# A decoder kernel on eight cores: rewritten top-k and batch attention, a turned-round convolution, spaced row fetches, and expert weights read in place

## The chip, the cores and the metric

The kernel runs on eight cores of one Trainium2 chip, cores 0 to 3 on one die and 4 to 7 on the other. Every core runs the same program on its own order of the 32 batches. A core has TensorE (PE in the profile, its weight loads PEld), VectorE (DVE), ScalarE (ACT), GpSimd (POOL) and SyncE (SP, which issues transfers). The metric is the device time of the slowest core in microseconds, and of several runs the median.

## The reference

The model is a decoder of four layers on x of 32 batches x 128 rows x 128 columns, with a context of 120 rows x 96 columns per batch. The change touches four of its parts. The text and vision part of layer 0 keeps for each head the 32 largest of 120 scores, and feeds its mean over four heads through two linear maps, which scale and shift the rows before and after a causal convolution:

```python
scores = jnp.einsum('bthd,bghd->bhtg', Q, K) / np.sqrt(DH)
scores = jnp.where(vision_mask[:, None, None, :], scores, -jnp.inf)
topv, topi = jax.lax.top_k(scores, K_TOP)                 # 32 of 120
attn = zeros.at[bi, hi, ti, topi].set(jax.nn.softmax(topv, axis=-1))
c_t = jnp.einsum('btg,bgd->btd', attn.mean(axis=1), x_vision @ Wv) * text_mask[..., None]
x = layernorm(x_text, g_norm_in, b_norm_in)
scale_in, shift_in = jnp.split(c_t @ W_film_in + b_film_in, 2, axis=-1)
y = s4d(x * (1.0 + mod_gate * scale_in) + mod_gate * shift_in, ...)   # causal convolution per column
```

The two mixtures of experts (layers 0 and 1) send each row to the expert with the largest gate and take `act(x @ w1[e] + b1[e]) @ w2[e] + b2[e]`, with 8 experts, 128 columns and 512 inner ones. Between them stand a recurrence over time (wkv) and an attention to the context. The attention of layer 2 goes over batches: for each of 128 rows and 16 heads of 8 columns, a batch attends to the batches up to its own.

```python
scores = jnp.einsum('bsd,btd->bst', q, k)          # s, t: batches
scores = jnp.where(causal[None], scores, -jnp.inf)
out = jnp.einsum('bst,btd->bsd', jax.nn.softmax(scores, axis=-1), v)
```

## The kernel before

The program is a row of stages, each with a block per engine and a barrier of all engines at its end. The first seven work on all 32 batches on every core: L0self (attention with flow), topk (`topk_film`), the convolution (`s4d_convolve`), filmffn (`film_ffn`), L0ffn (`sorted_experts`), wkv (`wkv_mix`), L1x (attention to the context), L1ffn (`sorted_experts` again); L2self (`batch_axis_attention`) still reads all 32 batches but has queries of the core's own four alone, and the rest works on these four. X, the rows, lies in SBUF as 128 rows x 32 batches x 128 columns. In each block an engine runs its own instructions in written order; semaphores (`wait_ge`, `then_inc`, and `at` for the n-th batch) tie them together. SP loads the next stages' weights (`load_following`).

**topk.** The loop goes by batches, software-pipelined: in step n the batch n is the main one, n+1 the front (transpose of X, L3027; q, k, v, L3033 to L3035; scores, L3041), n-1 the output (P times a diagonal, L3050, giving the mean over heads transposed; its product with V, L3053; the film product, L3057) and n-3 the flip of the result for the convolution (L3063). DVE adds the mask's bias to the scores from PSUM into S (L3135), then four rounds of max (8 largest, L3125) and match_replace (L3128) for four heads; ACT takes the exponentials of S (L3081); DVE keeps the chosen ones (L3145, P), sums them (L3151), takes the row statistics of X (L3149, and bn_aggr and a small addition after it) and 1/sum, scaled by the mask (L3155, L3160). POOL makes the diagonals and the normalised and modulated rows.

**Convolution.** For each of 128 columns a 128 x 128 Toeplitz matrix is loaded as weights, and the 32 batches of that column move (L3336). Eight chunks of 16 columns, each copied back to Y by DVE (L3343).

**sorted_experts.** Rows are sorted by expert into 39 blocks of 128. POOL gathers a block's rows (L1954), PE transposes them (L2038), multiplies by the first matrix (L2047), ACT applies the activation, PE multiplies by the second (L2057) and DVE finishes the block. Which expert a block has is known only at run time: DVE loads the offset into a register and copies both matrices, 1024 columns, from the table W into a buffer ws (L2132); the first of these copies come ahead of the instructions that make the gather's indices (`source`, L2256 to L2258).

**wkv** and **L2self** begin by gathering X back, batch by batch (`fetch_rows`, L144, 32 gathers on POOL). wkv issues all 32 at the start and then works by eight groups of four batches. L2self issues twelve, and four more after each group. PE makes k and v side by side (L1450), DVE adds the bias (L1499) and multiplies k by two of the queries (L1505), POOL by the other two (L1415), DVE sums over the eight columns of a head (L1508). After the eighth group DVE applies mask, maximum and subtraction (L1511 to L1513), ACT the exponential, DVE and POOL multiply v by the weights for all 32 batches (L1521, L1419), and DVE sums over batches (L1525).

## Time and profile before

| | us |
|---|---|
| median of three runs | 2293.54 (2287.65 to 2297.78) |
| the profiled execution | 2301.59 |
| its span on the slowest core (core 5) | 2299.9 |
| spans of the eight cores | 2240.0 to 2299.9 |

The profile is a record of every instruction of one execution. Its table by stage gives, for a stretch of time, how long each engine was busy and at what clock TensorE was allowed to run; the order of time gives start, length, engine, line, and in brackets how long the engine had been idle and what ended that. A group of records such as "MATMUL x8" can be four products, as a product of fp32 values leaves two records. On core 5 the stages end at about 311 (L0self), 643 (topk), 699.6 (convolution), 840 (filmffn), 997 (L0ffn), 1190 (wkv), 1560 (L1x), 1735 (L1ffn) and 1882 us (L2self).

### The profile page before, as it was taken

The page shows a single profiled execution, that of the slowest core. Times are in us where ns is not written, and L with a number is a line of the kernel's source. Part 1 is how long each engine was busy: PE and PEld are TensorE (multiplying, and loading weights), DVE is VectorE, ACT ScalarE, POOL GpSimd, SP SyncE. Part 2 cuts the span into 40 slices and gives each one's busy share as a digit, 9 for nine tenths or more (in the row PEclk, how much of TensorE's full clock was granted, in tenths as well). Part 3 has the DMA queues.
Part 4 walks back from the last instruction along what each step waited for, and adds up shares of the span by engine and source line. Part 5 has one row for each costly group of instructions (what it writes and reads, how often), then busy time and mean ns, then how long its engine had stood idle before and what let it go on. Part 6 is the DMA issues. An engine that isn't in the chain of part 4 may idle for free. (4 is left out here: it accounts for less than half of the span.)

```text
span 2299.9 us, 34920 instructions; the slowest of 8 cores (2240.0 to 2299.9 us)
## 1 busy us (share of the span) xinstructions
PE 1541.1 (67%) x11980; PEld 1214.5 (53%) x11980; DVE 1370.7 (60%) x4717; ACT 729.1 (32%) x1895; POOL 808.3 (35%) x1117
## 2 busy tenths in 40 slices
PE   5989947777695763935538788774593125767668
PEld 4777734554484553922226666654592114646446
DVE  2577779999914644738963444446384964343342
ACT  2445533333303311623223333233370004322342
POOL 1699836666614423550121111111447510020200
PEclk9999956555657655977656777765795557878779
DMA  3000022200030044320002000009531001002000
GB/s 77 2 2 2 5 53 55 54 6 6 3 104 1 0 34 29 49 68 4 0 8 91 5 5 5 6 2 74 75 66 53 5 8 55 30 20 91 1 1 6
DMA packets 90240, 66.65 MB, mean 29 GB/s; under 512 B 28088, under 2 KB 84016, under 8 KB 89808
## 3 DMA queue, kind: packets, MB, share of 16 engines
q1 hardware_dynamic: 82016, 51.63, 12.4%
q0 software_dynamic: 5168, 11.91, 2.8%
q8 instruction: 98, 1.61, 0.3%
q10 hardware_dynamic: 2880, 0.86, 0.2%
q14 instruction: 78, 0.64, 0.1%
HBM read 52.55 MB, written 11.83 MB: 28 GB/s over the span
## 5 line engine op out<-in xcount | busy, mean ns | idle before, releaser
L439 POOL TENSOR_TENSOR L1x_ss<-L1x_ss,neghalf 128x2 f32<-128x2 f32 x32 | 22.6, 706 | 244.1 <-DVE L1x_ss L803 244.1
L3128 DVE MATCH_REPLACE8 topk_W<-topk_m,topk_W 128x120 f32<-128x120 f32 x384 | 98.4, 268 | 0.0
L1266 DVE TENSOR_REDUCE L0self_mpad<-L0self_bank 128x8 f32<-128x1024 f32 x64 | 75.4, 1219 | 30.4 <-PE L0self_bank L1095 30.4
L486 PE MATMUL L1x_bank<-L1x_q,L1x_k 32*120 32x128 f32 x1024 | 84.0, 313 | 0.0
L3125 DVE MAX8 topk_m<-topk_W 128x8 f32<-128x120 f32 x384 | 79.8, 271 | 0.0
L852 DVE COPY L1x_k<-L1x_bank 128x480 f32<-128x480 f32 x32 | 21.0, 657 | 98.0 <-PE L1x_bank L577 98.0
L1203 ACT ACTIVATE L0self_PT<-L0self_bank 128x1024 f32<-128x1024 f32 x64 | 65.5, 1024 | 42.7 <-PE L0self_bank L1110 42.7
L486 PEld LDWEIGHTS L1x_bank<-L1x_q,L1x_k 32*120 32x120 f32 x1024 | 70.5, 207 | 11.9 <-issue 7.6
L1110 PE MATMUL L0self_bank<-L0self_mT,L0self_sel 32*128 32x128 f32 x1024 | 75.9, 287 | 0.8 <-DVE L0self_mT L1281 0.4
L1110 PEld LDWEIGHTS L0self_bank<-L0self_mT,L0self_sel 32*128 32x128 f32 x1024 | 63.5, 190 | 14.2 <-DVE L0self_mT L1281 6.5
L3057 PE MATMUL topk_bank<-topk_wf,topk_cT 128*128 128x512 f32 x64 | 62.6, 1079 | 11.7 <-ACT topk_cT L3093 11.7
L682 ACT ACTIVATE L1x_oT<-L1x_bank 128x128 f32<-128x128 f32 x32 | 8.9, 278 | 184.5 <-PE L1x_bank L514 184.5
L666 ACT ACTIVATE L1x_PT<-L1x_bank 120x1024 f32<-120x1024 f32 x64 | 62.2, 1024 | 8.2 <-PE L1x_bank L486 8.2
L3050 PE MATMUL topk_bank<-topk_diag,topk_P 128*120 128x128 f32 x256 | 60.4, 410 | 5.4 <-POOL topk_diag L2988 5.4
L1954 POOL DMA_INDIRECT L0ffn_xb<-L0ffn_rows,L0ffn_source x39 | 38.2, 979 | 72.4 <-DVE L0ffn_source L2258 46.1
L1954 POOL DMA_INDIRECT L1ffn_xb<-L1ffn_rows,L1ffn_source x39 | 37.9, 971 | 73.1 <-DMA L1ffn_rows<-L1ffn_prob 42.8
L2412 PE MATMUL wkv_out_ps<-wkv_Wo,wkv_y 128*128 128x128 f32 x64 | 16.4, 438 | 69.9 <-DVE wkv_r L2542 65.2
L3081 ACT ACTIVATE topk_ex<-topk_S,topk_nmx 128x120 f32<-128x120 f32 x128 | 40.0, 382 | 61.2 <-DVE topk_nmx L3130 61.2
L3050 PEld LDWEIGHTS topk_bank<-topk_diag,topk_P 128*120 128x120 f32 x256 | 51.2, 291 | 11.8 <-POOL topk_diag L2988 6.7
L3336 PE MATMUL conv_ps<-Y,toeplitz 128*128 128x32 f32 x256 | 54.8, 401 | 1.5 <-PEq L64 1.5
L2993 POOL TENSOR_TENSOR topk_film<-topk_film,topk_bf 128x256 f32<-128x256 f32 x32 | 23.2, 725 | 92.3 <-ACT topk_film L3087 92.3
L3336 PEld LDWEIGHTS conv_ps<-Y,toeplitz 128*128 128x128 f32 x256 | 54.7, 333 | 1.7 <-issue 1.7
(839 smaller groups left out, 4953.5 us busy)
## 6 DMA issues: line engine op xcount, KB each, us to landing
toeplitz<-s4d_kernel SPq DMA_DIRECT2D x8, 1024.0 KB, 8.0
L2experts_table<-in_L_experts SPq DMA_DIRECT2D x8, 514.5 KB, 9.5
L3experts_table<-in_L_experts SPq DMA_DIRECT2D x8, 514.5 KB, 8.7
L0ffn_W<-in_L_experts_w SPq DMA_DIRECT2D x1, 4096.0 KB
L1ffn_W<-in_L_experts_w SPq DMA_DIRECT2D x1, 4096.0 KB
L0ffn_finished<-L0ffn_z SPq DMA_DIRECT2D x9, 256.0 KB
L1ffn_finished<-L1ffn_z SPq DMA_DIRECT2D x9, 256.0 KB
L0ffn_rows<-X SPq DMA_DIRECT2D x1, 2048.0 KB, 30.1
```

Source lines behind the costliest of these rows:

```text
L486: last = pe.matmul(scores[0:K, j, c * T:(c + 1) * T], k4[rows, c, :], q4[rows, c, :], start=True, stop=True)
L666: act.activation(PTs[p][:, own], scores[0:K, own].rearrange("k j (c t) -> k j c t", t=T), ACT.Exp, scale=scale).then_inc(pT_ready[half], 1)
L1110: last = pe.matmul(scores[:, j, c * T:(c + 1) * T], sel[rows(j), c, :], mT[half][rows(j), :], start=False, stop=True, skip_group_check=True)
L1203: act.activation(PTs[n % 2][:, own], scores[:, own, :].rearrange("k j (c t) -> k j c t", t=T), ACT.Exp, scale=-scale).then_inc(P_ready[hal ...
L1266: dve.tensor_reduce(mpad[half][:, own, 0:4], scores[:, own, :].rearrange("t j (c k) -> t j c k", k=T), AX.X, ALU.max).then_inc(max_ready[h ...
L1954: pool.indirect_dma_start(xb[:, k, :], None, rows, bass.IndirectOffsetOnAxis(ap=source[:, k:k + 1], axis=0)).then_inc(x_in[k % XS], 16)
L3050: last = pe.matmul(aT_ps, P[:, h, :], diag[:, h, :], start=h == 0, stop=h == H - 1)
L3057: pe.matmul(film_ps, cT[:], wf[:], start=True, stop=True).then_inc(R.film_psum, 1)
L3081: act.activation(ex[:, h, :], S[:, h, :], ACT.Exp, bias=nmx[:, h:h + 1], scale=scale).then_inc(R.exp_ready, 1)
L3125: dve.max(m8[:, q, h, :], src[:, h, :]).then_inc(R.sorted_, 1)
L3128: dve.match_replace(W[:, h, :], m8[:, q, h, :], src[:, h, :], TAKEN).then_inc(R.taken, 1)
L3336: last = pe.matmul(ps[c % LANES4][:, k % CH, :], toeplitz[:, k, :], Yd[:, k, :], start=True, stop=True)
```

## The change

- **L0self** also takes the row statistics of its results on DVE, once each, and keeps them for topk; its loop has one more step.
- **topk**: the statistics, the sum of the chosen weights and the addition of the bias leave DVE. The bias is added by PE, as a product of one row of ones with the bias row per head, into the PSUM bank of the scores; max, match_replace and the exponentials read the scores in PSUM. ACT takes the exponentials of the 32 chosen scores a second time with a running sum. P, the maxima and the sums have two buffers, V three; ACT scales V and the film rows. PE's order and ACT's order are rewritten.
- **Convolution**: 32 values of Y are the weights and the Toeplitz matrix moves; four columns use four groups of PE columns. The result has batches on partitions, so ACT copies it, PE transposes it, and DVE stores it.
- **sorted_experts**: DVE copies only the first matrix; PE loads the offset into a register of its own and reads the second matrix from W in place. `source` is made before the offsets and the first copies.
- **wkv**: eight gathers at the start, then four at a time behind the transposes and the groups; SP waits for the first four rows before it loads what follows.
- **L2self**: all 32 gathers at the start; SP waits likewise. k stays in PSUM with its bias from a one-row product; DVE multiplies two batches of k by all four queries (1024 elements) and sums. Mask, maximum, subtraction and exponential go by pairs of queries. DVE multiplies v by the weights in chunks of eight batches, and PE adds them up over batches with the identity as weights. POOL has no products left. The bias of v moves to the transposed output.

The core of the diff:

```diff
 # L0self, DVE
+                    dve.bn_stats(st3[w % 2][:], tile(X, w)).then_inc(stats3, 1)
...
+                    dve.bn_aggr(core.x_mv[:, w, :], st3[w % 2][:]).then_inc(mean_var3, 1)
...
-            for n in range(first, last_step):
+            for n in range(first, last_step + 1):
 # L2self
-            core.fetch_rows(pool, range(3 * GR))
...
-                    pool.tensor_tensor(score_products[j][:], heads(kv[:, g * GR:(g + 1) * GR, 0:D]), query(j, GR), ALU.mult).then_inc(pool_product, 1)
-                core.fetch_rows(pool, range((g + 3) * GR, min(B, (g + 4) * GR)))
+            core.fetch_rows(pool, range(B))
...
+                pe.matmul(kp[g % 2][:], core.ones[0:1, :], brow[0:1, 1, :].unsqueeze(1).to_broadcast([1, GR, D]), start=True, stop=False,
+                          skip_group_check=True)
                 for b in range(GR):
-                    last = pe.matmul(kvp[g % 2][:, b, :], xT[g % 2][:, b * T:(b + 1) * T],
-                                     w[:, 1:3, :].rearrange("e a d -> e (a d)"), start=True, stop=True)
+                    last = pe.matmul(kp[g % 2][:, b, :], xT[g % 2][:, b * T:(b + 1) * T], w[:, 1, :], start=False, stop=True,
+                                     skip_group_check=True)
...
+                    for b in range(CHUNK):
+                        last = pe.matmul(op[:, 2 * half:2 * half + 2, :], core.ident[:], weighted[n % VL][:, b, :, :],
+                                         start=c == 0 and b == 0, stop=c == CHUNKS - 1 and b == CHUNK - 1)
 # sorted_experts, PE and DVE
             def down(k):
+                w = pe.value_load(offset[0:1, k:k + 1], min_val=0, max_val=(E - 1) * 2 * F)
...
-                    last = pe.matmul(py[k % 2][:, 0:D], hT[k % 2][:, f * 128:(f + 1) * 128], ws[k % WL][:, F + f * D:F + (f + 1) * D],
+                    last = pe.matmul(py[k % 2][:, 0:D], hT[k % 2][:, f * 128:(f + 1) * 128], W[:, bass.ds(w + F + f * D, D)],
...
-                dve.tensor_copy(ws[k % WL][:], W[:, bass.ds(w, 2 * F)]).then_inc(R.w_ready, 1)
+                dve.tensor_copy(ws[k % WL][:], W[:, bass.ds(w, F)]).then_inc(R.w_ready, 1)
 # wkv, SP and POOL
+            core.wait_rows(sp, 0)
             core.load_following(sp)
...
-            core.fetch_rows(pool, range(B))
+            core.fetch_rows(pool, range(2 * GR))
+            if core.pending is not None:
+                for g in (2, 3):
+                    pool.wait_ge(S_.x_psum, g - 1)
+                    core.fetch_rows(pool, range(g * GR, (g + 1) * GR))
...
+                core.fetch_rows(pool, range((g + 4) * GR, min(B, (g + 5) * GR)))
 # topk, PE
+                        at(pe, R.exp_ready, f - 1, H)
+                        pe.wait_ge(R.taken, (f - 1) * ROUNDS * H + H)
+                    for h in range(H):
+                        one = slice(h * Dh, h * Dh + 1)
+                        pe.matmul(scores[:, h, :], core.ones[one, :], vbias[one, f * TC:(f + 1) * TC], start=True, stop=False)
 # topk, ACT
+                        act.activation(chosen_ex[:, h], m8[n % 2][:, :, h, :], ACT.Exp, bias=nmx[n % 2][:, h:h + 1], scale=scale,
+                                       accum_out=sm[n % 2][:, h:h + 1]).then_inc(R.sum_ready, 1)
 # topk, DVE
-                    dve.tensor_tensor(S[:], scores, vb.unsqueeze(1).to_broadcast([T, H, TC]), ALU.add).then_inc(R.scores_ready, 1)
...
-                    dve.bn_stats(st[:], tile(X, n)).then_inc(R.stats, 1)
...
-                    dve.tensor_reduce(sm[:], P[:], AX.X, ALU.add).then_inc(R.sum_ready, 1)
 # convolution, PE
-                    last = pe.matmul(ps[c % LANES4][:, k % CH, :], toeplitz[:, k, :], Yd[:, k, :], start=True, stop=True)
+                    last = pe.matmul(ps[c % BUF][i % 4 * B:(i % 4 + 1) * B, i // 4, :], Yd[:, d, :], toeplitz[:, d, :], start=True, stop=True)
...
+                    last = pe.transpose(turned_ps[c % BUF][:, i].rearrange("t j b -> t (j b)"), by_batch[c % 2][:, i, :], core.ident[:])
```

On PE, one step of topk before, from the product with the diagonal (`diag`) to the next; `bank` is PSUM, `anti` flips rows, `cs` is the context:

```order
L3050 MATMUL topk_bank<-topk_diag,topk_P 120x128 x4
L3053 MATMUL topk_bank<-topk_aT,topk_V 128x128
L3057 MATMUL topk_bank<-topk_wf,topk_cT 128x512
L3063 MATMUL topk_bank<-Y,anti 128x128
L3027 MATMUL topk_bank<-ident,X 128x128
L3033 MATMUL topk_bank<-topk_xT,topk_wq 128x128
L3034 MATMUL topk_bank<-topk_cs,topk_wk 128x120
L3035 MATMUL topk_bank<-topk_wv,topk_cs 120x128
L3041 MATMUL topk_bank<-topk_kT,topk_qT 128x120 x4
```

The same step on PE now:

```order
L3081 MATMUL topk_bank<-topk_diag,topk_P 120x128 x4
L3084 MATMUL topk_bank<-topk_aT,topk_V 128x128
L3088 MATMUL topk_bank<-topk_wf,topk_cT 128x512
L3046 MATMUL topk_bank<-ident,X 128x128
L3052 MATMUL topk_bank<-Y,anti 128x128
L3059 MATMUL topk_bank<-topk_xT,topk_wq 128x128
L3060 MATMUL topk_bank<-topk_cs,topk_wk 128x120
L3061 MATMUL topk_bank<-topk_wv,topk_cs 120x128
L3069 MATMUL topk_bank<-topk_vbias,ones 128x120 x4
L3072 MATMUL topk_bank<-topk_kT,topk_qT 128x120 x4
```

The transpose of X and the flip of Y have changed places, and four bias products stand ahead of the scores.

On PE, one block of the first experts before (`xb` the gathered rows, `ph` and `py` the two results in PSUM):

```order
L2038 MATMUL L0ffn_tp<-ident,L0ffn_xb 128x128
L2047 MATMUL L0ffn_ph<-L0ffn_xbT,L0ffn_ws 128x128 x4
L2054 MATMUL L0ffn_py<-L0ffn_b_parts,L0ffn_hot_b 128x128
L2057 MATMUL L0ffn_py<-L0ffn_ws,L0ffn_hT 128x128 x4
L2038 MATMUL L0ffn_tp<-ident,L0ffn_xb 128x128
```

One block on PE now (ISA is a register instruction):

```order
L2071 MATMUL L0ffn_ph<-L0ffn_xbT,L0ffn_ws 128x128 x4
L2075 TENSOR_LOAD L0ffn_offset
L2075 ISA x2
L2079 MATMUL L0ffn_py<-L0ffn_b_parts,L0ffn_hot_b 128x128
L2082 ISA
L2082 MATMUL L0ffn_py<-L0ffn_W,L0ffn_hT 128x128
```

A load of the offset stands between the two matrices, and each of the four products of the second, of which one is shown, has its own register instruction.

On DVE, the end of the last score group and the values of L2self before:

```order
L1499 TENSOR_TENSOR L2self_kv<-L2self_kvp,L2self_brow 128x1024
L1505 TENSOR_TENSOR L2self_score_products<-L2self_kv,L2self_q 128x512 x2
L1508 TENSOR_REDUCE L2self_S<-L2self_score_products 128x16x4 x4
L1511 TENSOR_TENSOR L2self_S<-L2self_S,L2self_mask 128x512
L1512 TENSOR_REDUCE L2self_mx<-L2self_S 128x16
L1513 TENSOR_TENSOR L2self_S<-L2self_S,L2self_mx 128x512
...
L1521 TENSOR_TENSOR L2self_value_products<-L2self_kv,L2self_S 128x4096
L1524 TENSOR_REDUCE L2self_zs<-L2self_S 128x16
L1525 TENSOR_REDUCE L2self_o<-L2self_value_products 128x128
```

The same on DVE now:

```order
L1524 TENSOR_TENSOR L2self_products<-L2self_kp,L2self_q 128x1024 x2
L1528 TENSOR_REDUCE L2self_S<-L2self_products 128x2x64 x2
L1533 TENSOR_TENSOR L2self_S<-L2self_S,L2self_mask 128x1024
L1534 TENSOR_REDUCE L2self_mx<-L2self_S 128x32
L1535 TENSOR_TENSOR L2self_S<-L2self_S,L2self_mx 128x1024
L1537 TENSOR_TENSOR L2self_r<-X,L2self_bo 128x512
L1548 TENSOR_TENSOR L2self_weighted<-L2self_v,L2self_S 128x8x128 x8
L1552 TENSOR_REDUCE L2self_zs<-L2self_S 128x32
```

The sums over batches (L1525) are gone from DVE; on PE 64 products of the identity with `weighted`, 256 columns each, do them.

## Rows read from the trace of the kernel before

**Rows 1.** Busy us by stage, core 5; then PEclk, DMA share, GB/s.

```profile
0.00:311.00 311.00, 250.65 (x3712) 203.57 (x3712) 193.30 (x499) 140.54 (x327) 216.72 (x368) 0.94 0.08 16
...
311.00:643.00 332.00, 238.15 (x929) 160.28 (x929) 310.89 (x1829) 106.73 (x416) 189.13 (x288) 0.57 0.14 30
...
643.00:699.60 56.60, 54.68 (x256) 54.54 (x256) 8.16 (x8) 0.00 (x0) 0.00 (x0) 0.50 0.37 106
...
1735.00:1882.00 147.00, 34.81 (x116) 27.23 (x116) 112.48 (x96) 7.89 (x13) 67.39 (x47) 0.57 0.05 14
```

**Rows 2.** Groups by line, 340-600 us: busy us, mean ns | idle.

```profile
L3135 DVE TENSOR_TENSOR topk_S<-topk_bank,topk_vbias 128x480 f32<-128x480 f32 x26 | 16.9, 651 | 0.0
...
L3151 DVE TENSOR_REDUCE topk_sm<-topk_P 128x4 f32<-128x480 f32 x26 | 16.5, 635 | 0.0
...
L3149 DVE BATCH_NORM_STATS2 topk_st<-X 128x6 f32<-128x128 f32 x26 | 7.5, 288 | 0.0
```

**Rows 3.** Order of time in topk: start, us, what, [idle <-releaser].

```profile
359.93 1.75 PEld L3050 LDWEIGHTS topk_bank<-topk_diag,topk_P 128*120 128x120 f32 x8 [0.21 <-issue]
...
360.53 1.25 ACT L3081 ACTIVATE topk_ex<-topk_S,topk_nmx 128x120 f32<-128x120 f32 x4 [1.38 <-DVE topk_nmx L3130]
...
363.70 2.07 PE L3057 MATMUL topk_bank<-topk_wf,topk_cT 128*128 128x512 f32 x2 [0.37 <-ACT topk_cT L3093]
...
365.57 0.63 PE L3063 MATMUL topk_bank<-Y,anti 128*128 128x128 f32 x2
...
366.00 0.42 PE L3027 MATMUL topk_bank<-ident,X 128*128 128x128 f32 x1
...
366.78 0.79 PE L3033 MATMUL topk_bank<-topk_xT,topk_wq 128*128 128x128 f32 x2 [0.37 <-ACT topk_xT L3072]
...
368.94 0.51 PEld L3041 LDWEIGHTS topk_bank<-topk_kT,topk_qT 32*128 32x128 f32 x8 [0.83 <-ACT topk_kT L3077]
...
369.67 1.54 PEld L3050 LDWEIGHTS topk_bank<-topk_diag,topk_P 128*120 128x120 f32 x7 [0.21 <-issue]
```

**Rows 4.** Order of time, film product of a later step.

```profile
538.49 0.30 PEld L3057 LDWEIGHTS topk_bank<-topk_wf,topk_cT 128*128 128x128 f32 x2 [0.56 <-ACT topk_cT L3093]
```

**Rows 5.** Table of the stretch round that step.

```profile
534.00:542.00 8.00, 4.42 (x29) 3.01 (x29) 7.91 (x51) 3.28 (x13) 4.40 (x9) 1.00 0.03 6
```

**Rows 6.** One line, convolution: ns min/median/max, first and last start.

```profile
L3336 PE MATMUL conv_ps<-Y,toeplitz x256: 392/401/401, 642.9 to 697.3; 128*128 128x32 f32 x128
```

**Rows 7.** Order of time in L0self, 32 columns of weights.

```profile
152.68 0.65 PE L1118 MATMUL L0self_bank<-L0self_PT,L0self_V 128*32 128x128 f32 x16
```

**Rows 8.** Table of 60 us of the first experts' block loop.

```profile
925.00:985.00 60.00, 60.00 (x541) 59.65 (x540) 48.54 (x155) 41.30 (x150) 28.68 (x26) 1.00 0.34 49
```

**Rows 9.** Order of time, copies of the experts' matrices.

```profile
885.77 2.18 DVE L2132 COPY L0ffn_ws<-L0ffn_W 128x1024 f32 x3 [0.82 <-issue]
...
933.17 0.69 DVE L2132 COPY L0ffn_ws<-L0ffn_W 128x1024 f32 x1 [0.39 <-issue]
```

**Rows 10.** One line, wkv's scan: core 5, then core 0.

```profile
L2498 DVE TENSOR_TENSOR_SCAN wkv_pp<-wkv_decays,wkv_k x32: 397/399/427, 1014.2 to 1147.6; 128x128 f32<-128x128 f32 x32
...
L2498 DVE TENSOR_TENSOR_SCAN wkv_pp<-wkv_decays,wkv_k x32: 394/399/428, 1008.1 to 1119.3; 128x128 f32<-128x128 f32 x32
```

**Rows 11.** Order of time, one of wkv's 32 gathers.

```profile
1004.84 0.95 POOL L144 DMA_INDIRECT X<-L0ffn_finished,place  x1 [0.27 <-issue]
```

**Rows 12.** Order of time in L2self on PE and DVE.

```profile
1746.36 1.89 PE L1450 MATMUL L2self_kvp<-L2self_w,L2self_xT 128*128 128x256 f32 x8
...
1747.74 1.23 DVE L1499 TENSOR_TENSOR L2self_kv<-L2self_kvp,L2self_brow 128x1024 f32<-128x1024 f32 x1 [2.68 <-remote]
...
1760.19 3.62 PE L1450 MATMUL L2self_kvp<-L2self_w,L2self_xT 128*128 128x256 f32 x8
...
1807.53 0.69 DVE L1511 TENSOR_TENSOR L2self_S<-L2self_S,L2self_mask 128x512 f32<-128x512 f32 x1
...
1862.37 7.46 DVE L1525 TENSOR_REDUCE L2self_o<-L2self_value_products 128x128 f32<-128x4096 f32 x1
```

More of the change, by code:

```diff
@@ L2254, in _ @@
                 expert_weights(k)
[L2255 to L2258 removed]
+            dve.tensor_copy(core.place[:], pos[:]).then_inc(R.step, 1)
+            links[0] += 1
+            dve.wait_ge(R.step, links[0])
             def add_up(k):
@@ L3009, in step @@
                     at(pool, R.offset, d)
-                if 0 <= e < B:
+                if has(e):
                     at(pool, R.film_out, e)
                     pool.tensor_tensor(tile(FO, e), tile(FO, e), bf[:, 2 * D:4 * D], ALU.add).then_inc(R.film_out_biased, 1)
-            steps(step)(pool)
+            for n in range(-2, B + 3):
+                step(n)
             pool.wait_ge(R.y_ready, B)
@@ new lines, in reciprocal @@
+                def reciprocal():
+                    at(dve, R.sum_ready, d, H)
+                    dve.reciprocal(rz[d % 2][:], sm[d % 2][:]).then_inc(R.recip_ready, 1)
+                if has(n):
+                    at(dve, R.scores_psum, n)
+                    largest(0)
+                    if n >= 1:
+                        at(dve, R.kept, n - 1)
+                    take(0)
+                    dve.tensor_scalar(nmx[n % 2][:].unsqueeze(2), m8[n % 2][:, 0, :, 0:1], -scale, None, ALU.mult).then_inc(R.negmax, 1)
+                    if has(d):
+                        reciprocal()
+                    for q in range(1, ROUNDS):
+                        largest(q)
+                        take(q)
@@ L3160, in step @@
-                    dve.tensor_scalar(rz[:], rz[:], 1.0 / H, tmask[:, n:n + 1], ALU.mult, ALU.mult).then_inc(R.rz_ready, 1)
-            steps(step)(dve)
+                    if n >= 2:
+                        at(dve, R.attnT_psum, n - 2)
+                    dve.scalar_tensor_tensor(out=P[n % 2][:], in0=W[:], scalar=-2e38, in1=ex[:], op0=ALU.is_lt, op1=ALU.mult).then_inc(R.kept, 1)
+                elif has(d):
+                    reciprocal()
+            for n in range(-2, B + 3):
+                step(n)
```

442 lines of the change are left out of this document (230 added, 212 removed).

## The prediction

> **What bounds the kernel now.** The time is that of the slowest core, core 5 in the profiled execution, which took 2301.6 us, 8 us above the median of 2293.5; sums below are made on it, and 8 us come off at the end. Every stage ends with a barrier of all engines, so stage times add, and the first view to read is the table by stage of core 5 [rows 1]. Three stages matter: topk has DVE busy 311 of 332 us; the convolution has PE and its weight loads busy 55 of 57 us; L2self has DVE busy 112 of 147 us. To be seen there too is PE's granted clock: 0.57, 0.50 and 0.57 of full speed, that is mostly the lower of its two levels, 1.2 GHz, though PE does not rest in the convolution at all. Last I read each changed stage's order of time, for which wait ends last.
>
> **L0self (+1 us, 0 to +2).** It gains bn_stats and bn_aggr per batch on DVE, 0.29 us for the first [rows 2]. PE is what that stage waits for most, so they fit in DVE's gaps; the added step at the end is a tail of about two such instructions and a wait.
>
> **topk (+12 us, -63 to +53).** A batch takes 9.74 us (from one P·diag product to the next, 359.93 to 369.67) [rows 3]. From DVE go the bias addition 0.65, the sum 0.64, bn_stats 0.29 [rows 2] and three small ones, about 2.0 us in all, so DVE alone could go at 7.75 us. But PE's own sequence is nearly as long as DVE's. In the new order the four exps of batch n stand ahead of the next scores, because the scores stay in PSUM and are overwritten only when read. Walk along PE at 1.2 GHz [rows 3]: P·diag to film product 3.77 us as before, less 0.17 since the film copies no longer stand ahead of ACT's copy of aT; film to the flip of Y 1.87; then the transpose 0.43 and the flip 0.43, under which ACT's copy now hides, 0.86 instead of 1.21; q, k, v 1.63 (366.78 to 368.41, as the scores at 368.94 follow 0.53 idle); then, where k's copy took 0.53, also V's copy 0.2 and the exps 1.25, so 2.0; then four one-row bias products, nearest to which are the score products, 0.73 (368.94 to 369.67), and the scores 0.73. That is 3.60 + 1.87 + 0.86 + 1.63 + 2.0 + 1.46 = 11.4 us: at the low clock PE and ACT, not DVE, set the batch, and the stage gets 1.66 x 32 = 53 us longer. At the high level the film product takes 1.13 instead of 2.07 us [rows 4, 5]; PE's pieces, some 8 us of the 11.4, shrink by that ratio to 4.4, and the sequence is 7.8: DVE's 7.75 then binds, and the stage gets 2.0 x 32 = 63 us shorter. What clock it gets decides. Before it was 0.57 and DVE made PE wait in its fast stretches; PE waits less often now, so I take 0.68, an estimate between 0.57 and the 0.94 of L0self [rows 1]: (0.68 - 0.50) / 0.50 = 36% of the time fast, 11.4 - 0.36 x 3.6 = 10.1 us a batch, +0.37 x 32 = +12.
>
> **Convolution (-30 us, -20 to -38).** 256 records of 0.40 us each follow one another without a gap, bound by loading 128 columns of weights for 32 moving ones [rows 6]. Turned round, 32 columns are loaded and 128 move, four products side by side in column groups. L0self has just this form: 16 records in 0.65 us at the high clock [rows 7], so 256 take 10.4, or 19 at the low one. Added are 32 transposes; per record the P·diag product needs 2.06 / 8 = 0.26 us [rows 3], so 8 us low or 4.5 high. ACT's and DVE's copies of eight chunks run beside PE, and the last pair is a tail of 1.5. So 29 us low and 16.5 high against 56.6; I lean to the low clock, since the stage stays at 0.50 now. The film stage's weights are issued at the start of this stage; if they come late, up to 10 us are given back.
>
> **Experts (+8 us, -8 to +55; two stages, 39 blocks each).** The block loop is bound by PE: over 60 us PE is busy 60.0 at clock 1.00 [rows 8]. Half of DVE's 0.69 us copy goes, and that gains nothing, since DVE was not the bound. What is added is on PE: per block one register load and six register instructions ahead of and between its products. The trace shows this load on DVE only: 0.39 us of gap ahead of a copy that follows other work, 0.82 ahead of the first copy [rows 9]. On PE it costs nothing if the sequencer runs ahead while four queued products of the other matrix finish (0.5 us), and at most the 0.8 us of a first load. I take 0.2 us x 78 = +16, the 0.39 half hidden; ends 0 and +62. The gather indices are now made ahead of the three first copies (2.18 us) [rows 9] and the bookkeeping before these: gathers start 4 us earlier, -4 x 2 = -8.
>
> The Trainium skill ("DMA: Bandwidth & Descriptors", section "Latency and other measured facts") gives tensor_load a floor of about 600 ns. By that alone, fully exposed, an estimate would be 0.6 x 78 = +47 us in place of +16; the gap of 0.39 us on DVE [rows 9] says that a good part of it hides behind earlier work, and the rows decide here.
>
> **wkv (-15 us, -22 to -2).** From its first to its last scan of the decays core 5 takes 133.4 us, core 0 only 111.2 for the same work [rows 10]. In core 5 ACT and DVE stand still for nothing in the program while POOL issues 32 gathers back to back, 1.22 us apart (0.95 and a gap of 0.27) [rows 11]. The change issues 8, then four per group. If the gathers are the cause, 22 us are to be had; the eight at the start and SP's loads remain, so I take 15. SP's loads now wait for the first four gathers; the stage behind needs them 190 us later.
>
> **L2self (-27 us, -45 to +10).** Scores: from DVE's first group (1747.74) to the mask (1807.53) 59.8 us, 7.5 a group [rows 12]. DVE now has two products and two sums of 1024 elements a group, nearest to which is 1.23 us for 1024 elements from PSUM: 4.9. PE has per group the transposes 1.1, the k and v products 3.62 low or 1.89 high [rows 12], and a bias product of 512 columns that costs what the film product does, 2.07 or 1.13: 6.8 low, 3.6 high. POOL's 32 gathers at 1.22 us [rows 11] make 4.9. So 4.9 to 6.8 a group; I take 5.7, or -14 us. Values: from the mask to the last sum, 1807.53 to 1869.83, 62.3 us of DVE alone [rows 12]. Now DVE has per half mask, maximum, subtraction (3 x 1.23) and eight products of 1.23, twice 13.5 = 27 us; PE adds up with 64 products of 256 columns, of which four take 1.89 us high or 3.62 low [rows 12]: 30 or 58 us, after about 9 us for the first softmax and chunk. So 39 or 67, and PE, not DVE, is the bound. PE is then busy without rest with wide products, as in the experts' loop at 1.00 [rows 8]: mostly high, 42 us, -20. Since all 32 gathers are now issued back to back here, a part of wkv's loss can come to this stage: +7.
>
> **Sum.** 1 + 12 - 30 + 8 - 15 - 27 = -51. From 2301.6 that is 2250.6 in a run like the profiled one, and less 8 it is 2242 us.
>
> **Rivals.**
> 1. *topk goes fast.* Removing DVE's waits keeps PE at 2.4 GHz, and the batch goes at DVE's 7.75 us: -63 instead of +12, 2242 - 75 = 2167. For it: PE and DVE would then be equally long. Against: the stage's clock of 0.57 [rows 1], though PE is busy 72% of it.
> 2. *PE stays at 1.2 GHz in all that was moved to it.* topk +53 for +12, the value sums 67 us for 42, the scores 6.8 a group for 5.7: 41 + 25 + 9 = +75, 2317 us, slower by 1%. It decides against the change once these terms together pass 51. For it: the convolution at 0.50 with PE busy throughout [rows 1]. Against: L0self at 0.94 [rows 1].
> 3. *The register load stops PE in the blocks.* If PE can't run ahead of it, a block costs the 0.82 of a first load and 0.39 for the register instructions between the products, 1.2 x 78 = 94 us instead of 16: 2320, slower. It decides from 67 / 78 = 0.86 us a block.
> 4. *The spacing doesn't do what it is for.* wkv keeps its 22 us, since the halts have another cause than the gathers, or L2self takes them over in full: +15 and +15, 2272.
>
> **How the numbers follow.** Forecast 0.48, with its own range of 2205 to 2280; rival 1 0.17; rival 2 0.12; rival 3 0.10; rival 4 0.13. The range of 2165 to 2320 holds all these centres; what falls beyond, and mixtures of rivals 2 and 3, make the 2 in 10 that are left. Half a per cent, 11.5 us, is about what a measurement of this kernel can tell from no change. Faster by more: the forecast but its upper tail, rival 1, and most of rival 4, 0.71. Within: the forecast's and rival 4's upper tails and the mild cases of rivals 2 and 3, 0.11. Slower: the rest of 2 and 3, 0.18.
>
> **What would show it.** topk: the distance of two P·diag groups in one batch, 10.1 us, and whether PE waits for exps (PE bound) or DVE for scores. Convolution: 29 us from first product to last copy. Experts: the distance of two blocks, 2.00 us before, 2.2 expected; PE's idle time ahead of the second matrix. wkv: 118 us from first to last scan on core 5. L2self: groups 5.7 us apart, products of the sums 0.47 us each at the high clock, DVE waiting for PE. A clock above 0.8 in topk, or blocks over 2.8 us, makes the forecast wrong.

## The result, and the profile after

The changed kernel takes 2220.64 us (median of four runs, 2213.48 to 2222.61) against 2290.60 (2285.96 to 2297.78) for the kernel before: a ratio of 0.9686, with an interval of 0.965 to 0.9722. That is 70 us less, where 51 less had been forecast. In some executions one die runs at a lower clock and the time is some per cent longer; the ratios leave these out, while the medians and ranges given with them count every run. The profiled execution took 2222.28 us. The view of the cores shows their spans and mean granted clocks:

```profile
core 1: 2220.6 us, clock 0.741
...
core 5: 2161.1 us, clock 0.754
...
die 0 (median of its cores): 2213.0 us, clock 0.746
die 1 (median of its cores): 2163.1 us, clock 0.752
```

The slowest core is now core 1, and all of die 0 is some 50 us behind die 1. Before it was core 5 and die 1. In this program one die loses time in the stages that gather rows (told below), and which one it is depends on the chip, so the longer die of before (core 5) is compared with the longer one of after (core 1). The table by stage, with the columns of [rows 1], on core 1: topk, convolution, L0ffn, wkv, L2self. The last three lines are L0ffn, wkv and L2self on core 5:

```profile
313.50:652.20 338.70, 251.64 (x1188) 173.46 (x1189) 255.24 (x1632) 146.08 (x672) 177.31 (x257) 0.56 0.13 28
652.20:669.80 17.60, 15.40 (x288) 12.80 (x289) 8.29 (x8) 6.51 (x8) 0.00 (x0) 0.91 0.64 110
812.80:965.20 152.40, 114.45 (x848) 109.84 (x846) 81.97 (x295) 59.58 (x203) 51.70 (x52) 0.75 0.47 50
965.20:1133.80 168.60, 73.29 (x192) 40.25 (x193) 139.65 (x228) 47.16 (x74) 58.30 (x68) 0.65 0.07 17
1675.70:1798.60 122.90, 72.74 (x324) 56.73 (x325) 69.90 (x74) 11.71 (x19) 26.73 (x29) 0.74 0.08 20
...
814.80:954.30 139.50, 111.78 (x848) 107.47 (x846) 82.42 (x295) 59.82 (x203) 52.05 (x52) 0.78 0.62 55
954.30:1121.60 167.30, 72.93 (x193) 40.05 (x193) 139.62 (x228) 47.35 (x74) 58.82 (x68) 0.66 0.07 17
1648.70:1748.50 99.80, 65.62 (x324) 51.97 (x325) 69.91 (x74) 11.93 (x19) 26.67 (x29) 0.81 0.12 25
```

Each stage measured from its first product (wkv from its first transposed copy) to that of the next, with the forecast beside it:

| stage | before, core 5 | after, core 1 | difference | forecast |
|---|---|---|---|---|
| L0self | 315.0 | 313.5 | -1.5 | +1 |
| topk | 327.9 | 338.7 | +10.8 | +12 |
| convolution | 56.8 | 17.6 | -39.2 | -30 |
| filmffn | 140.7 | 143.0 | +2.3 | 0 |
| L0ffn and L1ffn | 329.9 | 323.3 | -6.6 | +8 |
| wkv | 193.8 | 168.6 | -25.2 | -15 |
| L1x | 372.2 | 371.0 | -1.2 | 0 |
| L2self | 145.8 | 122.9 | -22.9 | -27 |
| the rest | 417.8 | 422.0 | +4.2 | 0 |
| span | 2299.9 | 2220.6 | -79.3 | -51 |

The spans differ by 79 us and the medians by 70, because the profiled execution of before was 11 us above its median and that of after 2 above.

**topk** gained nothing. Its granted clock is 0.56, as it was 0.57 before [rows 1]; what changed is the engine that sets the step. DVE's busy time fell from 311 to 255 us, and PE now waits for ACT. One step in order of time, core 1 (columns as in [rows 3]):

```profile
400.18 0.80 PE L3069 MATMUL topk_bank<-topk_vbias,ones 1*128 1x120 f32 x8 [1.74 <-issue]
...
400.73 0.68 PE L3072 MATMUL topk_bank<-topk_kT,topk_qT 32*128 32x120 f32 x8
...
401.33 2.06 PE L3081 MATMUL topk_bank<-topk_diag,topk_P 128*120 128x128 f32 x8
...
404.92 2.07 PE L3088 MATMUL topk_bank<-topk_wf,topk_cT 128*128 128x512 f32 x2 [0.37 <-ACT topk_cT L3127]
...
406.11 0.18 DVE L3174 RECIPROCAL topk_rz<-topk_sm 128x4 f32<-128x4 f32 x1 [2.70 <-ACT topk_chosen_ex L3134]
...
407.57 0.79 PE L3059 MATMUL topk_bank<-topk_xT,topk_wq 128*128 128x128 f32 x2
...
409.72 1.13 ACT L3119 ACTIVATE topk_ex<-topk_bank,topk_nmx 128x120 f32<-128x120 f32 x4
```

The film product (L3088) of 2.07 us shows the low level, 1.2 GHz: the granted clock is 0.50 from 400 to 411 us. The bias products (L3069) can overwrite the scores only when ACT's four exps (L3119) have read them: in 30 of its 32 gaps before L3069 PE stands 1.74 us, and the profile names no releaser though the exps end just then (the next ones run from 409.72 to 410.85; L3069 follows at 410.95). DVE stands 2.70 us until ACT has the chosen exps (L3134). This step, from one L3069 to the next, is 10.95 - 0.18 = 10.77 us. Measured from film product to film product on core 1, 18 of the 31 steps take 10.77 us and 11 take 9.3 to 9.5, as part of them runs at the high level; the mean is 10.06, where the kernel before has 9.73.

**The convolution** runs at clock 0.91, where it had 0.50 [rows 1]. One line each, core 1: the products, the last copies, and wkv's scan, which answers to [rows 10]:

```profile
L3376 PE MATMUL conv_ps<-toeplitz,Y x256: 272/281/492, 652.2 to 666.1; 128*32 128x128 f32 x128
...
L3407 DVE COPY Y<-conv_turned_ps x8: 1003/1064/1074, 656.4 to 667.9; 128x512 f32<-128x512 f32 x8
...
L2531 DVE TENSOR_TENSOR_SCAN wkv_pp<-wkv_decays,wkv_k x32: 395/398/427, 978.8 to 1091.0; 128x128 f32<-128x128 f32 x32
```

From the first scan to the last it is 112.2 us now on the longer die, where it was 133.4 against 111.2 on the other.

**The experts.** The same 60 us of block loop as in [rows 8], and three blocks in order of time, both on core 5:

```profile
885.00:945.00 60.00, 60.00 (x541) 59.65 (x540) 43.32 (x158) 41.44 (x149) 27.56 (x28) 1.00 0.41 54
```

```profile
880.94 1.11 PE L2082 MATMUL L0ffn_py<-L0ffn_W,L0ffn_hT 128*128 x8
881.88 0.27 PE L2062 MATMUL L0ffn_tp<-ident,L0ffn_xb 128*128 128x128 f32 x1
881.99 1.06 PE L2071 MATMUL L0ffn_ph<-L0ffn_xbT,L0ffn_ws 128*128 128x128 f32 x8
882.88 0.22 PE L2079 MATMUL L0ffn_py<-L0ffn_b_parts,L0ffn_hot_b 96*128 96x128 bf16 x1
882.94 1.11 PE L2082 MATMUL L0ffn_py<-L0ffn_W,L0ffn_hT 128*128 x8
...
884.95 1.11 PE L2082 MATMUL L0ffn_py<-L0ffn_W,L0ffn_hT 128*128 x8
```

PE is busy 60.00 us with 541 records, the very numbers of before, and a block takes 2.00 us (882.94 less 880.94). The register load on PE cannot be seen at all; only DVE's share fell, from 48.5 to 43.3.

**L2self** has a new halt. Core 1 in order of time, and then core 5 at the same place in its program:

```profile
1697.46 0.37 PE L1454 MATMUL L2self_vp<-L2self_w,L2self_xT 128*128 128x128 f32 x1 [1.75 <-issue]
...
1700.11 0.95 POOL L145 DMA_INDIRECT X<-L1ffn_finished,place  x1 [0.27 <-issue]
...
1700.37 0.37 PE L1454 MATMUL L2self_vp<-L2self_w,L2self_xT 128*128 128x128 f32 x1 [2.54 <-issue]
...
1703.28 0.37 PE L1454 MATMUL L2self_vp<-L2self_w,L2self_xT 128*128 128x128 f32 x1 [2.54 <-issue]
...
1714.30 2.35 DVE L1524 TENSOR_TENSOR L2self_products<-L2self_kp,L2self_q 128x1024 f32<-128x1024 f32 x2 [22.61 <-remote]
...
1715.73 0.60 ACT L1483 ACTIVATE L2self_v<-L2self_vp 128x512 f32<-128x512 f32 x1 [29.77 <-remote]
...
1774.03 14.08 PE L1461 MATMUL L2self_op<-L2self_weighted,ident 128*128 128x256 f32 x64 [0.35 <-DVE L2self_weighted L1548]
```

```profile
1663.29 2.35 DVE L1524 TENSOR_TENSOR L2self_products<-L2self_kp,L2self_q 128x1024 f32<-128x1024 f32 x2 [1.51 <-PE L2self_kp L1447]
...
1667.82 2.34 DVE L1524 TENSOR_TENSOR L2self_products<-L2self_kp,L2self_q 128x1024 f32<-128x1024 f32 x2
```

While POOL issues its gathers, PE on core 1 starts one record of a product in 2.91 us (1700.37, 1703.28), with no releaser in the program, DVE stands for 22.6 us and ACT for 29.8, and the profile finds nothing in the program that they wait for. From the stage's start to the first score group it takes 38.6 us on core 1 and 14.6 on core 5. Once past it, groups stand 4.53 us apart (1667.82 less 1663.29), and the second 64 records of the value sums take 14.08 us, 0.22 each, at the high clock.

### The profile page after: what moved, and what is told of

Same layout as the page of the kernel before. It is cut to its first block and busy times, and to the rows that moved or that the text cites. A ratio compares the mean times of both kernels' runs of the same rounds, so it can differ in the third digit from the quotient of the medians.

```text
span 2220.6 us, 36788 instructions; the slowest of 8 cores (2160.1 to 2220.6 us)
## 1 busy us (share of the span) xinstructions
PE 1540.4 (69%) x12476; PEld 1208.5 (54%) x12476; DVE 1263.8 (57%) x4569; ACT 780.2 (35%) x2165; POOL 757.9 (34%) x1068
## 5 line engine op out<-in xcount | busy, mean ns | idle before, releaser
L440 POOL TENSOR_TENSOR L1x_ss<-L1x_ss,neghalf 128x2 f32<-128x2 f32 x32 | 22.6, 706 | 244.1 <-DVE L1x_ss L804 244.1
L1204 ACT ACTIVATE L0self_PT<-L0self_bank 128x1024 f32<-128x1024 f32 x64 | 65.5, 1024 | 42.8 <-PE L0self_bank L1111 42.8
L3009 POOL TENSOR_TENSOR topk_diag<-ident,topk_rz 128x512 f32<-128x512 f32 x32 | 33.3, 1040 | 125.5 <-DVE topk_rz L3174 125.5
L3088 PE MATMUL topk_bank<-topk_wf,topk_cT 128*128 128x512 f32 x64 | 66.4, 1141 | 11.7 <-ACT topk_cT L3127 11.7
L3069 PE MATMUL topk_bank<-topk_vbias,ones 1*128 1x120 f32 x256 | 22.2, 427 | 55.1 <-issue 50.6
L2138 ACT ACTIVATE L0ffn_hT<-L0ffn_ph,L0ffn_b1c 128x128 f32<-128x128 f32 x156 | 44.5, 369 | 24.3 <-PE L0ffn_ph L2071 21.2
L593 PE MATMUL L1x_bank<-L1x_PT,L1x_U 120*32 120x128 f32 x1024 | 52.8, 372 | 0.0
L2071 PE MATMUL L0ffn_ph<-L0ffn_xbT,L0ffn_ws 128*128 128x128 f32 x312 | 45.5, 294 | 10.3 <-DVE L0ffn_ws L2158 10.3
L3453 POOL TENSOR_TENSOR filmffn_rs<-filmffn_ve,neghalf 128x4 f32<-128x4 f32 x24 | 27.0, 1130 | 73.9 <-DVE filmffn_ve L3548 73.9
```

The lines of the kernel that those rows point to most:

```text
L593: last = pe.matmul(outT_ps[j * R:(j + 1) * R, c * T:(c + 1) * T], U[t % 3][0:K, 2, c * J + j, :], PTs[1 - p][:, j, c, :], start=True, stop ...
L1204: act.activation(PTs[n % 2][:, own], scores[:, own, :].rearrange("k j (c t) -> k j c t", t=T), ACT.Exp, scale=-scale).then_inc(P_ready[hal ...
L2071: last = pe.matmul(ph[k % 2][:, f * 128:(f + 1) * 128], ws[k % WL][:, f * 128:(f + 1) * 128], xbT[k % XL][:], start=True, stop=True)
L3088: pe.matmul(film_ps, cT[:], wf[:], start=True, stop=True).then_inc(R.film_psum, 1)
```

## The experiments

Four questions: is topk's clock what keeps its gain away; what the convolution and the register load cost by themselves; whether rows of gathers cause the halts; and what all this gives together. Ratios are against runs of the kernel before on the same chip. Three chips were used: chip 1 for experiments 3, 4, 7 and the first of 2, chip 5 for 1, 5, 8 and the first of 9, chip 7 for the others; so ratios compare better than medians do. Stage times are of the profiled execution. A stage's time is that from its first product to the next stage's.

**1. The clock in topk.** One PE product that nobody reads, of 384 columns, is put where PE waits for the exps; it writes to a free part of PSUM.

```
 # in topk_film, PE, ahead of the bias products
+ pe.matmul(bank[:, 4, 128:512], core.ident[:], wf[:, 0:384], start=True, stop=True)
  at(pe, R.exp_ready, f - 1, H)
```

> The changed kernel with a useless product added on PE in each step of topk, 384 columns into an unused part of PSUM, in the gap where PE waits for the exponentials (1.74 us in each step). Theory one (the clock decides, and a PE that rests less is granted the high level): the clock of the stage rises from 0.56 to over 0.8, a step falls from 10.0 to about 8.3 us, and the time by 50 us. Theory two (filling one gap doesn't raise the clock): the stage stays at 339 us or gets longer by what the product sticks out, 0 to 16 us.

2182.02 us (2178.91 to 2185.42), ratio 0.9481 [0.9438, 0.9524]. topk takes 278 to 291 us on the eight cores in place of 338.7. The table of 260 us of topk on core 1, first of after, then with the filling product, and then the fast step in order of time:

```profile
320.00:580.00 260.00, 193.96 (x937) 134.56 (x937) 206.50 (x1324) 114.61 (x531) 132.41 (x196) 0.56 0.16 34
```

```profile
320.00:580.00 260.00, 209.79 (x1155) 133.07 (x1154) 241.77 (x1543) 134.71 (x622) 149.11 (x232) 0.77 0.15 34
```

```profile
481.22 1.12 PE L3088 MATMUL topk_bank<-topk_wf,topk_cT 128*128 128x512 f32 x2 [0.37 <-ACT topk_cT L3127]
...
484.27 0.91 PE L3064 MATMUL topk_bank<-topk_wf,ident 128*128 128x384 f32 x2 [0.53 <-ACT topk_kT L3111]
...
485.44 0.50 PE L3069 MATMUL topk_bank<-topk_vbias,ones 1*128 1x120 f32 x8 [0.26 <-ACT topk_ex L3119]
...
488.45 1.12 PE L3088 MATMUL topk_bank<-topk_wf,topk_cT 128*128 128x512 f32 x2 [0.37 <-ACT topk_cT L3127]
```

More work for PE, and the kernel is about 39 us faster than the changed one (2220.64 less 2182.02; by the two ratios to the kernel before, 0.9686 and 0.9481, some 47). The film product goes from 2.07 to 1.12 us, near the 1.13 that it took at the high level in the kernel before, where the line of the product, on core 5, is

```profile
538.49 1.13 PE L3057 MATMUL topk_bank<-topk_wf,topk_cT 128*128 128x512 f32 x2 [0.37 <-ACT topk_cT L3093]
```

A step at the high level takes 7.23 us (481.22 to 488.45), and the granted clock went from 0.56 to 0.77. Not every step is fast: those that stay at the low level take 11.13 us, and the mean on core 1 is 8.53. So the clock decides in this stage, as the first rival said; with the change alone it stays low. Theory one came out a little short: 0.77 where over 0.8 was expected, and 39 to 47 us where 50 were.

**2. The old topk in the changed kernel, without and with the filling product.** `topk_film` is taken from the kernel before, with its DVE bias addition into S and its exps from S; in the second run PE also has the filling product.

```
- act.activation(ex[:, h, :], scores[:, h, :], ACT.Exp, bias=nmx[n % 2][:, h:h + 1], scale=scale).then_inc(R.exp_ready, 1)
+ act.activation(ex[:, h, :], S[:, h, :], ACT.Exp, bias=nmx[:, h:h + 1], scale=scale).then_inc(R.exp_ready, 1)
...
```

> The changed kernel with the topk stage of before (its row statistics are computed in both places). Theory one (at the low clock PE and ACT set the new step, 10.0 us against 9.74): the stage falls from 339 to 328 us and the time by 11 us, to about 2210, ratio to the kernel before 0.964. Theory two (the new topk is neutral or better than its trace says, because the old one runs slower beside the new parts): 2220 or more.

2209.2 us (2201.36 to 2225.35). topk takes 327.3 us, 11 less than the new one, which is its price as the change stands.

> The changed kernel with the topk stage of before and the same filler product in it, ahead of the product with the diagonal. Theory one (the old step is set by DVE at 9.73 us): the clock may rise, but the stage stays at 327 to 331 us. Theory two (the old step, too, hung on PE's clock): it falls by 20 us or more.

One run, 2202.28 us; topk 326 to 327. The same 260 us:

```profile
320.00:580.00 260.00, 184.47 (x815) 123.61 (x814) 256.60 (x1522) 87.11 (x337) 152.70 (x231) 0.73 0.16 33
```

Here the clock also rose, to 0.73, and it gave nothing, since DVE is busy 256.6 of 260 us. The four cases side by side, topk alone in us:

| | no filling product | with it |
|---|---|---|
| old topk | 327.3 | 326 to 327 |
| new topk | 338.7 | 278 to 291 |

Neither half pays alone; both together take 36 to 49 us off the stage.

**3. The convolution alone**, put into the kernel before.

```
- pe.matmul(ps[c % LANES4][:, k % CH, :], toeplitz[:, k, :], Yd[:, k, :], start=True, stop=True)
+ pe.matmul(ps[c % BUF][i % 4 * B:(i % 4 + 1) * B, i // 4, :], Yd[:, d, :], toeplitz[:, d, :], start=True, stop=True)
...
```

> The kernel before with the turned-round convolution alone. Theory one (stages add, and the convolution was bound by loading weights): the stage falls from 56.8 us to about 17.7 us on every core, as in the changed kernel, so the time falls by 39 us, ratio 0.983. Theory two (the weights of the film stage, issued at the start of the convolution, land too late once it is short): part of the 39 us comes back as a wait at the start of the film stage, gain 25 to 30 us, ratio 0.988.

2266.24 us (2254.03 to 2293.53), ratio 0.9853 [0.9826, 0.9879], which is 34 us of 2292 (28 to 40). The stage takes 17.4 to 20.1 us in place of 56.8, and filmffn behind it 138 to 143 as before: its weights do not come late. The gain is the stage's own. The clock, 0.50 before and 0.91 in the changed kernel, can make a factor of 1.8 out of the 3.2 between the two stage times; the rest is the form.

**4. Both matrices copied, no register on PE**, in the changed kernel.

```
- w = pe.value_load(offset[0:1, k:k + 1], min_val=0, max_val=(E - 1) * 2 * F)
...
- last = pe.matmul(py[k % 2][:, 0:D], hT[k % 2][:, f * 128:(f + 1) * 128], W[:, bass.ds(w + F + f * D, D)],
+ last = pe.matmul(py[k % 2][:, 0:D], hT[k % 2][:, f * 128:(f + 1) * 128], ws[k % WL][:, F + f * D:F + (f + 1) * D],
...
- dve.tensor_copy(ws[k % WL][:], W[:, bass.ds(w, F)]).then_inc(R.w_ready, 1)
+ dve.tensor_copy(ws[k % WL][:], W[:, bass.ds(w, 2 * F)]).then_inc(R.w_ready, 1)
```

> The changed kernel with the experts' part undone: DVE copies both matrices, PE reads the second one from the copy and loads no register; the earlier gather indices stay. Theory one (the register load on PE is hidden behind queued products, and DVE's copy was hidden too): blocks stay 2.00 us apart in both stages and the time is the same within 0.3% of the changed kernel, 2214 to 2227 us. Theory two (the load costs PE something per block, 0.2 us as forecast): the time falls by 16 us, to about 2205. Theory three (the half copy takes pressure off DVE and that counts): it rises by 10 us or more.

2223.02 us (2212.68 to 2233.08), ratio 0.9706 [0.9658, 0.9755]: not to be told from the changed kernel. L0ffn takes 151 to 156 us on the longer die and 142 to 148 on the other, against 152.4 on core 1 and 139.5 on core 5 of the changed kernel. Blocks are again 2.01 us apart at the high clock. Taking the load off PE wins nothing; the interval of the ratio is some 11 us to either side, and the finer proof that the load costs nothing is PE without a gap in the block loop.

**5. wkv's 32 gathers at the stage's start again**, in the changed kernel.

```
- core.fetch_rows(pool, range(2 * GR))
...
+ core.fetch_rows(pool, range(B))
```

> The changed kernel with wkv's gathers undone: all 32 back to back at the start of the stage, as before; SP still waits for the first rows. Theory one (a long row of gathers starves the engines of one die): on the slower die the stage goes back from 169 to about 193 us, on the other from 168 to about 172, and the time rises by 24 us to about 2244. Theory two (the 24 us came from SP's later loads or from something else in the change): the stage stays at 169 on both dies, and the time at 2220.

2242.38 us (2238.2 to 2273.89), ratio 0.9739 [0.9681, 0.9797]: slower than the changed kernel by 22 us in the medians and by 12 in the ratios. On die 0 wkv takes 178 to 192 us, on die 1 168 to 172. The scan, core 1 and core 5:

```profile
L2526 DVE TENSOR_TENSOR_SCAN wkv_pp<-wkv_decays,wkv_k x32: 395/399/427, 978.4 to 1113.6; 128x128 f32<-128x128 f32 x32
...
L2526 DVE TENSOR_TENSOR_SCAN wkv_pp<-wkv_decays,wkv_k x32: 392/399/474, 969.7 to 1081.1; 128x128 f32<-128x128 f32 x32
```

135.2 us against 111.4 for the same instructions: the halt comes back with the row of gathers, and on one die only.

**6. The new L2self alone**, put into the kernel before, to see whether its halt was only handed over from wkv.

```
- core.fetch_rows(pool, range(3 * GR))
...
+ core.fetch_rows(pool, range(B))
...
```

> The kernel before with the rewritten L2self alone. Theory one (L2self's own gain on the slower die is what the row of gathers leaves): the stage falls from 143 to about 98 us on one die and about 122 on the other, and the time to about 2270. Theory two (its halt came from the other parts of the change): the stage falls to 98 on both dies and the time to about 2247.

One run, 2268.64 us. L2self takes 119 to 123 us on one die and 99 to 100 on the other, with wkv, its gathers as before, at 182 to 195 and 172 to 175. So it was not handed over: it comes with the new L2self, and experiment 7 takes up its row of 32 gathers.

**7. L2self's gathers spaced**, in the changed kernel: twelve at the start, then four per group.

```
- core.fetch_rows(pool, range(B))
+ core.fetch_rows(pool, range(3 * GR))
+ for g in range(GROUPS - 3):
+     pool.wait_ge(product, 2 * (g + 1))
+     core.fetch_rows(pool, range((g + 3) * GR, (g + 4) * GR))
```

> The changed kernel with one thing changed: in L2self the gathers are twelve at the start and then four after each group's products, in place of 32 back to back. Theory one (a long row of gathers starves the other engines of instructions on the slower die, where PE issued one record each 2.9 us while the gathers ran): on cores 0 to 3 the stage falls from 123 to about 100 us, as on cores 4 to 7, and the time to about 2198. Theory two (the halt belongs to that die or to that place of the program whatever POOL does): the stage keeps its 123 us and the time stays at 2220; theory three (with gathers at 4.9 us per group and groups of 4.6 us, waiting for rows takes the place of the halt): stage at 110 to 115 us.

2215.73 us (2201.2 to 2224.36), ratio 0.9659 [0.9588, 0.9731]. L2self takes 108 to 116 us, alike on both dies: some 8 less than on the longer one, some 14 more than on the other. The first score group comes 11.5 to 16.1 us after the stage's start on all eight cores, where it took 38.6 on core 1 of the changed kernel. DVE on core 1:

```profile
1681.47 2.34 DVE L1527 TENSOR_TENSOR L2self_products<-L2self_kp,L2self_q 128x1024 f32<-128x1024 f32 x2
...
1691.09 2.35 DVE L1527 TENSOR_TENSOR L2self_products<-L2self_kp,L2self_q 128x1024 f32<-128x1024 f32 x2 [5.02 <-PE L2self_kp L1450]
```

The halt is gone, but some groups are now 9.6 us apart, others 4.5 to 7.7, since the rows come late: PE waits 4.76 us for a gather ahead of 1685.96, and DVE for PE. That is theory three. With twelve the spacing is too tight; the total cannot be told from the changed kernel.

**8. Fewer blocks' gathers ahead in the experts**, in the changed kernel.

```
- LEAD = 16
+ LEAD = 8
```

> The changed kernel with one number changed: in both expert stages 8 gathers are issued ahead of the block loop in place of 16, and each later one after a finished block as now. Theory one (the halts at the start of the block loop on the slower die come from the row of gathers): with half the row the first expert stage falls there from 152 to about 142 us, the second by some 5, and the time to about 2205. Theory two (the halts have another cause, as first use of code or a transfer of weights): both stages keep their times and the time stays at 2220; if eight ahead are too few, blocks wait for rows and the time rises.

2224.38 us (2212.96 to 2240.1), ratio 0.9673 [0.9606, 0.9741]. L0ffn on the longer die takes 144 to 150 us in place of 152; in the total nothing is to be seen. Inconclusive by itself.

**9. Together.** First the old topk, LEAD 8, and in L2self sixteen gathers, then four per group:

```
- LEAD = 16
+ LEAD = 8
...
- core.fetch_rows(pool, range(B))
+ core.fetch_rows(pool, range(4 * GR))
+ for g in range(GROUPS - 4):
+     pool.wait_ge(product, 2 * (g + 1))
+     core.fetch_rows(pool, range((g + 4) * GR, (g + 5) * GR))
```

> A version meant to be better than both: the changed kernel with the topk stage of before, 8 gathers ahead in the expert stages, and in L2self sixteen gathers at the start and then four after each group's products. If the parts add (topk -11, experts -12, L2self -10 on the slower die), about 2187 us; if pacing gives nothing beyond the old topk, about 2209.

2185.74 us (2183.51 to 2192.64), ratio 0.9498 [0.9453, 0.9544]. L0ffn takes 140 to 148 us, L2self 99 to 111.

Then the new topk with the filling product, LEAD 8, and L2self as in the last (the edit above and that of experiment 1):

> A version meant to beat both: the changed kernel with the filler product in topk, 8 gathers ahead in the expert stages, and in L2self sixteen gathers at the start and then four after each group. If the parts add: 2182 for the filler alone, less 12 in the first expert stage and 11 to 18 in L2self on the slower die, so about 2155 to 2160 us. If the gathers' part is noise, 2182.

2150.99 us (median of seven, 2145.45 to 2188.82), ratio 0.9355 [0.9324, 0.9386]. This beats both kernels, the changed one by some 70 us. In the profiled execution the dies are level (medians of their cores 2131.1 and 2138.5 us); topk takes 282 to 303 us, L0ffn 137 to 143, L2self 106 to 109 on die 0 and 97 to 104 on die 1. A shorter halt is left on die 0, though the gathers are spaced; DVE on core 3:

```profile
1634.05 2.36 DVE L1527 TENSOR_TENSOR L2self_products<-L2self_kp,L2self_q 128x1024 f32<-128x1024 f32 x2 [6.66 <-remote]
```

Last, two more products of 128 columns, ahead of PE's waits for aT and cT:

```
+ pe.matmul(bank[:, 4, 128:256], core.ident[:], wf[:, 0:128], start=True, stop=True)
  at(pe, R.attnT_ready, d)
...
+ pe.matmul(bank[:, 4, 128:256], core.ident[:], wf[:, 0:128], start=True, stop=True)
  at(pe, R.c_ready, d)
```

> The version before, with two more filler products in each topk step, 128 columns each, where PE waits for ACT's copies of aT and cT. Theory one (what counts is how little PE rests, and the stage still has clock to gain): clock from 0.78 to over 0.9, the stage from 288 to about 265 us, and 20 us off the time. Theory two (the step is by now set by DVE and ACT at the high clock): the stage stays within 5 us of 288.

2150.29 us (2124.44 to 2186.2), ratio 0.9307 [0.9238, 0.9376]. The 260 us of topk, core 1:

```profile
320.00:580.00 260.00, 209.53 (x1331) 141.49 (x1332) 255.26 (x1627) 145.08 (x661) 156.34 (x247) 0.89 0.15 35
```

topk falls to 273 us on all eight cores, and DVE, busy 255 of 260 us, is the bound again. That is 9 to 30 us less in the stage, while the total, whose runs are spread over 62 us, does not separate from the last.

## Why the prediction was right and wrong

The sign and most of the amount held: 2242 forecast, 2220.6 measured, 21 us lower and within the forecast's own range. Of its terms:

- **topk, +12, measured +10.8: a hit by two errors, and so in part luck.** PE and ACT set the step, as the walk along PE said, and DVE waits; the mean step is 10.06 us, where 10.1 was forecast. But the clock taken was 0.68 and is 0.56, and the step at the low clock was forecast at 11.4 and is 10.77, because the exps and copies ahead of the bias products take 1.74 in place of 2.0, and bias and scores 1.15 in place of 1.46 (400.18 to 401.33). By the forecast's own formula the right clock alone would have given (0.56 - 0.50) / 0.50 = 12% of the time fast, 11.4 - 0.12 x 3.6 = 11.0 us and +39. The statement that PE waits less often now, and so gets a higher clock, was wrong: it exchanged its waits for DVE for waits for ACT.
- **Convolution, -30, measured -39.** The form and the cost at the high level (16.5) were right; the lean to the low clock was the mistake, and the 29 us that it would give were seen in no run. The stage takes 17.6 us at 0.91. That the old products stayed at 0.50 said nothing of the new ones. The feared late weights did not show (experiment 3).
- **Experts, +8, measured -6.6: the step that failed.** The +16 for the register load on PE is 0: PE has the same 541 records in 60.00 us as before, and without the load the kernel is no faster (experiment 4). The -8 for the earlier gathers is near the -6.6, but no run took that part out by itself, and the cores of one die differ by as much (L1ffn 164.4 to 170.9 us on die 0), so it is not shown. The gap of 0.39 us on DVE [rows 9] was the wrong row to carry over: there the copy needs the register at once, while PE has the four products of the first matrix to run during the load. These were put at 0.5 us; they leave eight records, which take 1.06 us (881.99), more than even the 0.82 of a first load. The Trainium skill ("DMA: Bandwidth & Descriptors", section "Latency and other measured facts") gives tensor_load a floor of about 600 ns; a time from load to use may be so here too, but of the +47 us by that figure nothing shows in PE's row.
- **wkv, -15, measured -25.** The cause was right (experiment 5), and the part kept back for the eight gathers at the start was not needed: 112.2 us from first to last scan, near the 111 of the undisturbed die, where 118 was forecast. Of the 25 us, 21 lie between these scans; the other four are not explained.
- **L2self, -27, measured -23: again two errors that nearly cancel.** Groups take 4.53 us, near DVE's bound of 4.9 and not the 5.7 taken; with the values (37.7 us from the mask at 1750.54 to the end of PE's last sum at 1788.2, for 42) this would have been about -48 where -34 was forecast. Against it the halt, taken at 7, is 24 us on the longer die (38.6 less 14.6). On the other die, where it does not come, the stage takes 99.8.
- **The rivals.** The first did not come: though PE no longer waits for DVE, the clock did not rise. What it said of the step is shown by experiment 1: with the clock up it is 7.23 us where 7.8 was given. Of the second, topk did stay mostly at the low clock, but the moved products ran at the high one in convolution and value sums. The third fell: blocks are 2.00 us apart. The fourth was half right: the spacing does its work in wkv, while L2self, which lost its own spacing, pays 24 us.

## What to carry to other kernels

Before a stage is lightened on one engine, walk along the next one at both clock levels: the work taken from DVE here was worth nothing at 1.2 GHz and 36 us or more once a product that nobody reads held PE's clock up in its wait. A register load on PE cost nothing here, with 1.06 us of products queued ahead of its use. A row of indirect gathers at a stage's start can halt the other engines of one die, so issue about as many as the first groups need and the rest between groups; with too few, the groups wait for rows.

## What the runs showed of the hardware

Two things had not been expected. Adding PE work made a kernel 39 us faster, with the granted clock up from 0.56 to 0.77 (experiment 1).

And a row of gathers, 1.22 us apart on POOL, halts PE, DVE and ACT of one die's cores by some 10 to 27 us in a stage, while the same instructions on the other die run undisturbed. Which die it is goes with the chip, not with the kernel: on chip 1 die 1 is the longer in every profiled execution (experiments 2, first run, 3, 4 and 7), on chip 5 die 0 (1, 5, 8 and 9, first run). The kernel before, run beside them, follows: in six of seven runs on chip 1 die 1 is the longer, by 25 to 46 us, and in all seven on chip 5 die 0, by 19 to 75. So that the longer die was die 1 before and is die 0 after need not be the change's doing; the chips of those two executions are not on record. With the rows spaced the halt is nearly gone from wkv (110.7 to 112.8 us from first to last scan on the eight cores of the changed kernel, at most 119.6 in the last version of experiment 9), and in L2self it is gone with twelve gathers at the start (experiment 7) and down to some 7 us with sixteen (experiment 9, the second).

What the engines lack in a halt stays open: the profile calls it "remote" or "issue", and no run separated the possible causes. The Trainium skill ("Runtime: NRT & Kernel Launch", section "Instruction fetch mechanics") says that each engine's sequencer fetches its coming instructions through a DMA queue of its own while it executes the current ones, mostly hidden. Fetches that come late behind the gathers would be one such cause (theory one of experiment 7), but the trace speaks against it, as far as its records go. The DMA view of the changed kernel on core 1 has one packet of the kind "instruction" shortly before the halt (from 1684 to 1688 us, the first line; 1.4% of 16 engines' time, so 0.9 us). From 1687.5 to 1720 us, while the engines stand and after they have gone on, it has the packets of the gathers alone (the second line: packets, MB, share):

```profile
q8 instruction: 1, 0.02, 1.4%
...
q0 software_dynamic: 579, 1.18, 12.9%
```
